# Four row transfers of the first head begun by ScalarE, and the first residual sum held until the second batch's rows are scaled

**Profiler page.** The page is one execution under the profiler, slowest core; times in us unless marked ns, Lnnn a source line. Parts: engine busy times, 40 slices in busy tenths (PEclk is TensorE's granted clock), DMA queues, the critical chain, the costliest instruction groups (busy, mean ns, idle before and its releaser), DMA issues. The chain is left out here.

```text
span 1233.1 us, 35889 instructions
## 1 busy us (share of the span) xinstructions
PE 1144.1 (93%) x13481; PEld 858.9 (70%) x13481; DVE 1132.5 (92%) x1957; ACT 979.5 (79%) x2027; POOL 334.4 (27%) x739
## 2 busy tenths in 40 slices
PE   7897999999999999999999999999999999889897
PEld 4576677767677767776777767777776767666666
DVE  2446999999999999999999999999999999999995
ACT  2354888888888888888888888888888888766675
POOL 2113122521245122531244122521244122311001
PEclk9998999999999999999999999999999999989999
DMA  3101000100001000100001000110011000110000
GB/s 96 33 1 57 12 21 21 60 14 18 21 28 55 22 21 22 60 30 15 22 28 60 17 21 21 60 31 14 21 40 52 18 16 21 60 30 17 19 21 27
DMA packets 36977, 37.61 MB, mean 30 GB/s; under 512 B 5254, under 2 KB 36678, under 8 KB 36806
## 3 DMA queue, kind: packets, MB, share of 16 engines
q1 hardware_dynamic: 36806, 35.31, 9.3%
HBM read 22.51 MB, written 12.49 MB: 28 GB/s over the span
## 5 line engine op out<-in xcount | busy, mean ns | idle before, releaser
L737 PE MATMUL pair<-stack 98*128 98x128 bf16 (+1 forms) x3072 | 466.5, 247 | 39.7 <-ACT pen L1284 33.5
L1284 ACT ACTIVATE pen<-pair,top_b 128x746 bf16<-128x746 f32 x384 | 339.7, 885 | 122.3 <-DVE top_b L1469 117.6
L737 PEld LDWEIGHTS pair<-stack 98*128 98x128 bf16 (+1 forms) x3072 | 270.4, 98 | 236.7 <-ACT pen L1284 100.7
L1275 ACT ACTIVATE wT<-pair 128x384 f32<-128x384 f32 x768 | 335.3, 494 | 36.9 <-PE pair L737 35.9
L1469 DVE MAX8 top_b<-rest 128x8 f32<-128x746 f32 x384 | 356.0, 927 | 7.7
L1456 DVE MAX8 top_a<-pair 128x8 f32<-128x746 f32 x384 | 357.0, 930 | 6.6 <-PE pair L737 6.3
L1462 DVE MATCH_REPLACE8 rest<-top_a,pair 128x746 f32<-128x746 f32 x384 | 355.2, 925 | 0.6 <-issue 0.6
L737 PE MATMUL pair<-neg_big,pen 128*128 128x128 bf16 x2304 | 310.0, 220 | 0.0
L737 PEld LDWEIGHTS pair<-neg_big,pen 128*128 128x128 bf16 x2304 | 226.0, 98 | 1.9
L708 POOL CAST shift<-top_a 128x2 bf16<-128x2 f32 x192 | 37.4, 195 | 627.9 <-DVE top_a L1456 499.8
L737 PE MATMUL pair<-W_cols,wo_cols 128*128 128x128 f32 x1072 | 168.9, 288 | 4.8 <-ACT kT L1230 2.7
(11 more groups left out here) (168 smaller groups left out, 1181.5 us busy)
## 6 DMA issues: line engine op xcount, KB each, us to landing
qk_parts<-parts SPq DMA_DIRECT2D x48, 192.0 KB, 2.0
stack<-qk_parts SPq DMA_DIRECT2D x126, 72.0 KB
stack<-qk_parts SPq DMA_DIRECT2D x126, 48.0 KB
stack<-qk_parts SPq DMA_DIRECT2D x126, 24.0 KB
x_sb<-in_x_dram SPq DMA_DIRECT2D x16, 187.5 KB
out_dram<-res SPq DMA_DIRECT2D x7, 320.0 KB
out_dram<-res SPq DMA_DIRECT2D x8, 53.0 KB
W_rows<-in_L_tok_W_dram SPq DMA_DIRECT2D x1, 320.0 KB, 3.0
```

The lines of the kernel that those rows point to most:

```text
L737: return nc.tensor.matmul(o, lhsT=l, rhs=r, start=start, stop=stop, skip_group_check=True)
L1275: nc.scalar.activation(wT[:, (i // GROUP) % 2, 3 * f:3 * f + 3, i % GROUP, :], pair[2][:, f, 0:3 * P].rearrange("p (k q) -> p k q", q=P), ...
L1284: nc.scalar.activation(halves(pen[:, s, 0:N]), pair[s][:, :, 0:H2], ACT.Relu, bias=top_b[:, s, 7:8], scale=-1.0).then_inc(s_pen, 1)
```

**Starting point.**

| what | value |
|---|---|
| time, median of 3 runs | 1234.31 us (1233.99 to 1234.32) |
| the profiled execution: its time, its span | 1234.8 us, 1233.1 us |
| busy: TensorE, VectorE, ScalarE, GpSimd | 1144.1, 1132.5, 979.5, 334.4 us |
| the three top-16 operations of VectorE, 1,152 of them | 1068.2 us, 925 to 930 ns each |
| VectorE idle before the first MAX8 of a tile, by the whole trace | 6.6 us |
| the products nobody reads ahead of the first scores, 40 passes | 105.60 to 110.23 us |
| ScalarE idle before its copy at 116.18 us | 8.61 us |
| one row transfer of the first head | 24.0 KB; 572/589/1247 ns to issue (min, median, max), 1.9 us from issue to landing |

**Task.**

```python
h = tok_layer(x)                              # 5 taps, ReLU, normalised over the batch: 746 tokens
h = h + attention(layernorm(h))               # one dense head over 746 tokens
y = layernorm(h)
h = h + topk_attention(y)                     # below

def topk_attention(x):                        # h = 8 heads, TOPK = 16
    x = x + conv3(x)
    q, k, v = split(x @ qkv_w.T + qkv_b)
    logits = einsum('bmd,bpd->bmp', q * scale, k)
    idx = top_k(logits, 16)
    attn = softmax over the 16 selected keys
    return (attn @ v_selected) @ wo_w.T + wo_b
```

**Modification.** Parts 0 and 2 of the first head's rows are begun by SyncE as before; the four rows of part 1 (two of q, two of k) are begun by ScalarE, ahead of its work of the last period before step 0. `first_residual` waits for one more semaphore: all twelve tiles of `xn` of the first two batches. The constant `FILL_ENTRY` goes from 20 to 26.

```diff
-FILL_ROWS, FILL_ENTRY = 12, 20
+FILL_ROWS, FILL_ENTRY = 12, 26
...
                 rows = ((0, 1, 2), (3, 4), (5,)), ((5, 3, 0), (4, 1), (2,))
-                for part in range(3):
+                for part in (0, 2):
                     for w, ready in enumerate(((s_f_q1, s_f_q2, s_f_q3)[part], (s_f_k1, s_f_k2, s_f_k3)[part])):
                         sp.wait_ge(ready, 2)
                         for row in rows[w][part]:
...
             def first_residual():
                 pool.wait_ge(s_h2, NT)
+                pool.wait_ge(s_xn, 2 * NT)
                 nc.gpsimd.tensor_tensor(hT[:, 0, :].rearrange("p (t c) -> p t c", t=NT), h2[:],
...
                 late = front is not None and place(j) in A_AT
+                if (b, j) == (-1, -2):
+                    first_second_parts()
                 if masks is not None:
                     penalty(b, masks + 1, m + 1)
...
+            def first_second_parts():
+
+                for w, ready in enumerate((s_f_q2, s_f_k2)):
+                    act.wait_ge(ready, 2)
+                    for row in ((3, 4), (4, 1))[w]:
+                        nc.scalar.dma_start(stack[D * row:D * (row + 1), 0, w, :], parts[0:D, w, 1, :]
+                                            ).then_inc(s_stack_first, 16)
```

**Estimate beforehand.** VectorE, hardly resting from its first top-16 maximum on, was taken as the bound; 1.8 us there plus 1.3 ahead of tile 2, less 0.3 for stores, led to 1231.5 us, range 1230.8 to 1233.2.

**Effect.** New time over old: 0.9979, so close to no change.

The changed kernel took 1230.04 us (median of 12 runs, 1228.36 to 1231.24), the kernel before, run beside it, 1232.01 us (12 runs, 1230.94 to 1234.53). The ratio is 0.9979 with a 95% interval of 0.9972 to 0.9987: 2.6 us faster (0.0021 x 1232.0), between 1.6 and 3.4 us. The two medians as they stand are 2.0 us apart, the two means 2.7. The profiled execution of the changed kernel took 1230.96 us with a span of 1229.2 us.

A forecast was written before the change was run, and what follows sets the result against it.

The forecast's parts named there:

- the two holds: Before VectorE's first top-16 maximum: twelve row transfers begun in 8.24 us, and the second scaling half at 2.44 us beside GpSimd's sum.
- the level: Whole kernel's forecast time: 1231.5 us likeliest, range 1230.8 to 1233.2, taken as 1234.31 less 2.8.
- The first maximum, 1.8 us forecast: VectorE's first top-16 maximum starts near 113.2 instead of 114.98, with the second scaling back at 0.86 us: 1.8 us.
- SyncE done near 110, ScalarE's rows landed near 112: First head's row transfers: SyncE's eight at 0.69 us each; ScalarE's four, last start near 110.0, 1.9 us to landing.
- strongest way to no gain: Row transfers: both engines take turns at one issuer, twelve still need 8 us, scores stay at 114.07; about 1233.4 us.
- The clock, and 1.3 us in front of tile 2: With TensorE's pause cut to half a microsecond, full clock expected and VectorE's 1.34 us wait ahead of tile 2 gone.
- The 0.3 us taken off because SyncE's six large stores start while ScalarE's rows are in flight: Around the row transfers before the first maximum: 0.3 us deducted from the gain for stores overlapping ScalarE's rows.
- a sum of 3.1 us: Most the change could gain: 1.8 us at the first maximum plus 1.3 us ahead of tile 2.
- VectorE hardly rests: From the first top-16 maximum to the end VectorE is nearly always busy, so bringing that maximum forward sets the gain.

**Why the prediction had the two holds right and the level wrong.**

**Main cause.** The kernel became 0.21% faster (0.13 to 0.28%) because two things that held VectorE's first top-16 maximum went together: the landing of the first head's twelve rows, and VectorE's scaling of the second batch's rows, which GpSimd's sum had stretched from 0.86 to 2.44 us. Each alone leaves the other in place. With the four transfers moved to ScalarE and nothing else the kernel took 0.9993 of the time before (0.9983 to 1.0003), with the sum held back and nothing else 0.9999 (0.9989 to 1.0009), with more of the products nobody reads and nothing else 0.9989 (0.9979 to 0.9999); with transfers and sum together, and these products left at their old number, 0.9975 (0.9965 to 0.9985). The intervals of the single changes are wide, so the order of the starts shows it better: both together put that maximum 8.57 us behind SyncE's first row transfer, where two executions of the kernel before had 10.53 and 10.16; the transfers alone put it at 10.20, the held sum alone at 9.57. The rest of the gain lies between that maximum and the one of tile 2, the third tile of 128 rows: 14.16 us instead of 17.55 and 17.03.

**The first maximum, 1.8 us forecast.** Right: 10.53 - 8.57 = 1.96 us, or 1.58 against the second execution of the kernel before (10.16). The scaling fell to 0.86 us as forecast. The Trainium skill (SBUF — State Buffer, "Who interferes with whom") says that VectorE in a two-port mode and GpSimd share a port pair under an exclusive lock, so that the later one stands still. The trace agrees with such a block, as the scaling lost 2.44 - 0.86 = 1.58 us beside a sum that took 1.80; in which mode the scaling ran no run here shows.

**SyncE done near 110, ScalarE's rows landed near 112.** The first was right (110.05); the second came earlier. The forecast had ScalarE begin once its copies were done, at 107.6; it began its first transfer at 106.33, although two copies that stand before it in the program started at 106.40. Its four transfers took a median of 2.4 us to land and not 1.9, and the scores started at 111.43. This gave nothing, as the scaling ended at 112.79 anyway. The forecast's strongest way to no gain, one issuer at which the two engines take turns, fell: a transfer took a median 612 ns on ScalarE's queue beside 589 on SyncE's, and the twelve were begun in 5.92 us instead of 8.24. With the transfers moved and nothing else SyncE's eight took 5.06 us beside ScalarE's four, 0.63 us each, as in the executions where it began all twelve in 7.59. The Trainium skill (DMA: Bandwidth & Descriptors, "Issuing engines are not separate DMA queues") says that issuing from several engines saves only the sequencer's time for it, usually little; the trace agrees that the time for issuing is saved, and it was not little here: 2.3 us, beside 1.9 us from issue to landing.

**The clock, and 1.3 us in front of tile 2.** Right up to tile 2 in both profiled executions of the changed kernel: TensorE's pause ahead of the first scores fell from 3.84 to 0.17 and 0.34 us, the granted clock stayed at 1.00 (before: 0.50, 1.2 GHz), and the wait of 1.34 us went. In the second of them the clock fell later, to 0.50 between 124 and 126 us, and VectorE waited 0.93 us there, so that most of the 1.3 us was lost again. With the transfers and the held-back sum but without the added products TensorE paused for 2.12 us, the clock fell to 0.58 on average, and 0.51 us of the wait stayed. That the clock is the reason rests on these traces; by the times the products make no difference that can be seen (ratios of 0.9975 without and 0.9979 with them).

**The 0.3 us taken off because SyncE's six large stores start while ScalarE's rows are in flight.** Not found at the first maximum; by the times, whose interval is 1.6 to 3.4 us, a sum of 3.1 us would do as well as 2.8. In the execution without the added products, whose scores came latest, they started 7.90 us behind the first row transfer instead of 7.30, still in time for a scaling that ends at 8.67; one row transfer there took 3.4 us to land instead of 1.9, for a reason that stays open.

**The step that failed: the level.** The forecast of 1231.5 us was 1234.31 less 2.8, and the low end of its range, 1230.8, had room only for another size of the gain. The gain was 2.6 us, the forecast one 2.8. But 1234.31, from three runs within 0.33 us of each other, was no level to subtract from: these three and nine more had a median of 1232.01 us (1230.94 to 1234.53), the nine alone 1231.92, and 31 later runs 1233.32. From 1232.01 the same sum gives 1229.2 us and a range of 1228.5 to 1230.9, which holds the measured 1230.04.

The forecast set out from "VectorE hardly rests" behind the first maximum. The trace it was read from held 4.7 us of VectorE's waits behind tile 2, and these differ between executions of one kernel. Two profiled executions of the kernel before were 2.0 us apart. In the slower one the granted clock was at 0.57 (249 to 253 us) and 0.51 (1089 to 1096 us), and VectorE then waited 1.13 and 1.78 us for scores; in the other the first wait was absent and the second was 1.33 us. Of 31 runs of that kernel the 14 with a mean granted clock of 0.991 took 1233.92 to 1235.11 us and the 17 with a higher one 1231.26 to 1233.83; the execution read for the forecast had 0.991. These waits, 2.9 us in the two places alone, were not in the range. Why the clock falls there in one execution and not in the next stays open.

**What to carry to other kernels.**

Where two waits end within a few tenths of a microsecond of each other, price their removal together, and don't judge either by itself: here each alone gave no clear change and both gave 0.25%. A gain of 0.2% needs the spread of the old time in its range: three runs close together don't show it, and short waits far from the change, behind a stretch at the lower TensorE clock, are the place to look for it. Here the mean granted clock of a run told on which level it had been taken.

**What the runs showed of the hardware.**

- ScalarE began DMA transfers beside its copies: the transfer at 106.33 us started 0.07 us ahead of two copies that stand before it in the program, and the copies kept their length (two in 0.85 us, with and without the transfers).
- Beginning the same twelve transfers on SyncE took 7.59 us in two executions, 8.24 and 8.80 in two others: in each of the latter one transfer took 1.25 or 1.80 us instead of 0.59. What held it was not found.
- The granted clock of TensorE fell somewhere between 110.5 and 122.5 us in six of eight profiled executions; the two in which it did not are those of the changed kernel, with pauses of 0.17 and 0.34 us ahead of the first scores, and in one of them it fell right behind, to 0.81 and 0.50 from 122 to 126 us. With pauses of 0.66 us (transfers moved, nothing else) and 1.27 us (more products, nothing else) it stayed up through the first scores and fell later, in the first case behind another pause of 2.83 us. A pause of 3.19 us was followed by first scores of 1.43 us in one execution and of 0.81 us in another, with the clock still up.
